# Five of the sixteen gate products moved from VectorE to GpSimd

## What was changed

VectorE leaves out the products of blocks 2 to 6. GpSimd makes them with one instruction of the same shape, each right ahead of the power of the block before: product k+1, then root(k). Products 0, 1 and 7 to 15 stay on VectorE. Waits, operands and the counter are the same.

```diff
@@ VectorE
             gate_mul(0)
             for k in range(NBLK):
-                if k + 1 < NBLK:
+                if k + 1 < NBLK and k + 1 not in POOL_PRODUCTS:
                     gate_mul(k + 1)
                 beside(k, 0)
                 moments(k)
@@ GpSimd
+            def gate_mul(k):
+                pool.wait_ge(S["c_gate"], NH * (k + 1))
+                pool.wait_ge(S["c_ytr"], NH * (k + 1))
+                rows, gates = (ap[:, at:at + NH * BLK] for ap, at in ((work, 3072 + NH * BLK * (k % 3)), (work, 1024 + NH * BLK * (k % 2))))
+                g.tensor_tensor(rows, rows, gates, ALU.mult).then_inc(S["c_mul"], 1)
+
@@
             for k in range(NBLK):
+                if k + 1 in POOL_PRODUCTS:
+                    gate_mul(k + 1)
                 root(k)
                 if k == WC:
                     row_numbers()
@@
+POOL_PRODUCTS = range(2, 7)
```

## The computation

```python
def _L0_attn_ref(x, ...):
    xp = x @ in_proj_w.T + in_proj_b
    x1, x2 = jnp.split(xp, 2, axis=-1)          # 256 columns each
    u = silu(conv1d(x1) + conv_b)               # causal, 4 taps, per channel
    x_ssm = scan(u)                             # 16 states per channel
    x_gated = x_ssm * silu(x2)                  # the product that the change is about
    return x_gated @ out_proj_w.T + out_proj_b

x = _layernorm(x + _L0_attn_ref(x, ...))
x = _layernorm(x + _L0_ffn_ref(x, ...))         # shared expert + best of 8 experts
```

## Baseline

| what | value |
|---|---|
| time, median of 3 executions | 426.78 us (425.35 to 428.10) |
| profiled execution, its own time | 428.12 us |
| span of that profile | 426.3 us |
| TensorE busy | 346.2 us (81%) |
| VectorE busy | 323.4 us (76%) |
| ScalarE busy | 252.2 us (59%) |
| GpSimd busy | 224.0 us (53%) |
| granted TensorE clock, mean | 0.935 |

### One profiled run, no edit

How to read it: one execution, slowest core, us unless ns; L and a number is a source line. 1 busy time by engine, 2 the same in 40 slices (tenths; PEclk the granted TensorE clock), 3 DMA queues, 4 the chain that set the end, 5 groups by cost and what they waited for, 6 DMA issues and landing times.

```text
span 426.3 us, 8358 instructions
## 1 busy us (share of the span) xinstructions
PE 346.2 (81%) x2621; PEld 255.4 (60%) x2621; DVE 323.4 (76%) x1078; ACT 252.2 (59%) x483; POOL 224.0 (53%) x230
## 2 busy tenths in 40 slices
PE   0857999909999979999896749799999999999600
PEld 0313433304444437687685539699999999999600
DVE  8899999973488778999997845847867867777820
ACT  1454999973555547989877536225565565656520
POOL 9425656654010000214678687877777745455671
PEclk9986999967999999999999988989999999999955
DMA  4013764408531002121121151133233222211110
GB/s 104 6 43 64 152 117 89 111 25 234 219 158 73 3 1 76 49 75 51 51 82 56 34 120 58 53 102 90 77 95 106 78 70 77 58 57 38 43 52 18
DMA packets 46972, 32.65 MB, mean 77 GB/s; under 512 B 26721, under 2 KB 39777, under 8 KB 46929
## 3 DMA queue, kind: packets, MB, share of 16 engines
q1 hardware_dynamic: 41168, 18.07, 18.4%
q0 software_dynamic: 5184, 13.78, 9.0%
q10 hardware_dynamic: 576, 0.27, 0.3%
HBM read 16.23 MB, written 13.77 MB: 70 GB/s over the span
## 4 chain that ended last, share of the span: by engine, by line
PE 35%; POOL 12%; DVE 7%; issue 4%; ACT 2%; DMA 1%; POOLq 0%; SPq 0%; DVEq 0%; ACTq 0%
PE bank L504 7%; PE bank L501 7%; PE bank L515 7%; PE bank L518 6%; POOL sorted_rows L1283 6%; POOL out L1303 3%; PE bank L446 2%; PE bank L426 2%; POOL kk L1262 2%; PE bank L491 2%; PE bank L444 1%; DVE work L882 1%; DVE stats L1044 1%; DVE work L874 1%; POOL t_reg L1267 1%
## 5 line engine op out<-in xcount | busy, mean ns | idle before, releaser
L1303 POOL DMA_INDIRECT out<-u_reg,e_reg x71 | 68.3, 962 | 41.8 <-ACT u_reg L693 31.5
L685 ACT ACTIVATE u_reg<-bank 128x512 f32<-128x512 f32 x71 | 42.3, 597 | 63.4 <-PE bank L504 61.7
L1283 POOL DMA_INDIRECT sorted_rows<-t_reg,slot x64 | 63.8, 998 | 18.9 <-issue 18.8
L1226 POOL TENSOR_TENSOR work<-work 128x512 f32<-128x512 f32 x32 | 41.1, 1305 | 31.6 <-DVE work L764 20.0
L1262 POOL TENSOR_TENSOR kk<-var_a,half_neg 128x4 f32<-128x4 f32 x16 | 16.5, 1031 | 70.2 <-DVE var_a L1053 70.1
L1113 DVE SCALAR_TENSOR_TENSOR u_reg<-e_reg,bank 128x128 f32<-128x128 f32 x71 | 24.5, 346 | 31.7 <-PE bank L518 27.7
L501 PE MATMUL bank<-u_reg 128*128 128x128 f32 x284 | 44.7, 281 | 3.3 <-ACT u_reg L679 3.3
L504 PE MATMUL bank<-u_reg 128*128 128x128 f32 x284 | 45.2, 283 | 2.2 <-DVE u_reg L1106 2.1
L515 PE MATMUL bank<-u_reg 128*128 128x128 f32 x284 | 43.7, 277 | 0.0
L518 PE MATMUL bank<-u_reg 128*128 128x128 f32 x284 | 43.4, 275 | 0.0
L342 PE MATMUL bank<-work,w_in 128*128 128x512 f32 x64 | 34.5, 665 | 9.3 <-DVE work L764 9.1
(11 more groups left out here) (194 smaller groups left out, 765.3 us busy)
## 6 DMA issues: line engine op xcount, KB each, us to landing
work<-xT SPq DMA_DIRECT2D x32, 256.0 KB, 3.1
sorted_rows<-o_reg POOLq DMA_DIRECT2D x6, 786.0 KB, 4.4
e_reg<-sorted_rows SPq DMA_DIRECT2D x71, 65.5 KB
out<-u_reg,e_reg POOLq DMA_INDIRECT x71, 2.2
t_reg<-t_reg SPq DMA_DIRECT2D x8, 128.0 KB, 3.4
work<-ew SPq DMA_DIRECT2D x8, 128.0 KB, 4.5
t_reg<-ew SPq DMA_DIRECT2D x1, 1024.0 KB, 9.1
sorted_rows<-t_reg,slot POOLq DMA_INDIRECT x64
```

Source lines behind the costliest of these rows:

```text
L685: af(hs[j % 4], bank[2 + j % 3][:, :], ACT.Silu).then_inc(S["d_act"], 1)
L1226: g.tensor_tensor(acc[k % 3][h], acc[k % 3][h], tmp[h], ALU.add).then_inc(S["a_add"], 1)
L1283: g.indirect_dma_start(sorted_rows, bass.IndirectOffsetOnAxis(ap=slot[:, t:t + 1], axis=0), z_rows[:, t, :], None).then_inc(S[f"scat{b}"], 16)
L1303: g.indirect_dma_start(out, bass.IndirectOffsetOnAxis(ap=zs[j % ZN][:, DM:DM + 1].bitcast(I32), axis=0), yt[j % YR], None).then_inc(S[f"d_ ...
```

## Timing with the edit

Run time stayed within half a per cent, up by 0.43%.

The kernel with the change took 428.57 us (427.01 to 429.95, 20 executions), the kernel before 426.03 us (425.32 to 429.17, 20 executions). The ratio of the executions is 1.0043, with a 95% interval of 1.0025 to 1.0061: slower by 0.43%, about 1.8 us. The executions of the kernel before fall in two groups, near 425.5 and near 428.3 us, so its median moves with their mix, the ratio says more than the medians do, and the profiled one, of 428.12 us, is of the upper group.

A forecast was written before the change was run, and what follows sets the result against it. TensorE was taken to set the pace from 168 to 192 us; of the 6.1 us taken from VectorE, 0.4 us was kept to the end: 426.78 - 0.4 = 426.4 us, range 424.6 to 428.4.

The forecast's parts named there:

- the shift of block 1 comes over 1 us earlier: VectorE's shift of block 1, for which ScalarE waited 0.37 us, comes over 1 us earlier, so TensorE gains 0.37 us.
- The slower way that was named: GpSimd's product beside VectorE takes 4 us or more; projections 2 and 6 start 0.5 to 1 us late: about 428.5 us.
- the 2.6 us estimated: One product on GpSimd, estimated from its half-width sums of 1.305 us; 13 us for all five.
- TensorE set the pace: From 168 to 192 us TensorE sets the pace; between 158 and 200 us it waits once 1.5 us, twice 0.65 us.
- GpSimd's idle time: GpSimd idles 2.9 to 5.4 us ahead of each power in these blocks, so products fit; powers at most some tenths late.
- ScalarE's wait of 0.37 us: ScalarE waited 0.37 us for VectorE's shift of block 1, and TensorE then for ScalarE; TensorE gains those 0.37 us.

## Review

### Why the prediction was wrong

The forecast was 426.4 us, a gain of 0.4, with a range that ended at 428.4; the change made the kernel 0.43% slower (ratio 1.0043, 95% interval 1.0025 to 1.0061).

**The main cause.** Small instructions of VectorE stood still beside the products that GpSimd now made, until each product had ended. For every block GpSimd raises the variance to a power, VectorE makes the shift from it (128 x 4 elements), and the shift is the last input of ScalarE's normalised rows; those free the banks in PSUM for TensorE's projection two blocks later. With the change, the shifts of blocks 0 and 1, 0.14 us each before, took 1.55 and 1.77 us, and both ended within 0.02 us of the product beside them. Counted from the first matmul of the third stage, in which the blocks are gated, projected, normalised and routed, the projection of block 2 came 0.99 us later than before ((171.29 - 155.14) - (170.02 - 154.86)) and that of block 3 came 1.91 us later ((177.59 - 155.14) - (175.40 - 154.86)); the first sorted row, with which the routed rows begin to go to memory, was 1.91 us late as well (53.08 us from the stage's start against 51.17). With a fill of the same length in place of each product, which occupies GpSimd for 2.39 us but reads nothing (and leaves blocks 2 to 6 ungated), the shifts took 0.14 to 0.15 us, the first sorted row came 2.32 us earlier than with the change (50.76 against 53.08 us), and the time could not be told from that of the kernel before (0.9989, 0.9966 to 1.0011).

**The step that failed: the shift of block 1 comes over 1 us earlier.** The forecast took VectorE's instructions to keep their lengths when GpSimd works beside them, and counted only what the product's removal frees. The product left VectorE, but the instruction in front of it, the shift, now ran into the product on GpSimd: the shift of block 1 ended 1.91 us later than before instead ((174.12 + 1.77 - 155.14) - (173.56 + 0.14 - 154.86)). The two were put together by the order of the program: the end of the power releases the shift on VectorE and lets the next product start on GpSimd, and the shifts of blocks 0 and 1 came 0.87 and 0.61 us behind the start of the product. In blocks 2 to 4 the product had to wait for ScalarE's gates, began 0.19 to 0.33 us behind the shift and left it alone.

**The slower way that was named was another one.** It thought of the two engines on the same memory, but of the product as the one that is slowed: products of 4 us or more, late for their projections. They took 2.35 to 2.41 us, less than the 2.6 us estimated, and each was done before its projection began: the product of block 2 ended at 169.57 us and projection 2 began at 171.29; the product of block 3 ended at 175.87 and projection 3 began at 177.59. That this way was priced at about 428.5 us, and the median came out at 428.57, is chance. With VectorE making all products and GpSimd making five extra ones for nobody, the kernel took 0.86% more time, although no product came from GpSimd.

**What was right.** TensorE set the pace, the products fitted into GpSimd's idle time, and the gain was there once the stops were taken away: with the fills in place of the products the shift of block 1 came 1.13 us earlier, ScalarE no longer waited for it, projection 3 came 0.49 us earlier and the first sorted row 51.17 - 50.76 = 0.41 us earlier than before; 0.4 had been forecast from ScalarE's wait of 0.37 us. The product of block 6 hit the first sum of the routing instead of a shift, a stop of 2.0 us at 188.8 us, and cost nothing more at the first sorted row: projection 3 was 1.91 us late before it, and the first sorted row was 1.91 us late behind it.

**It could have been read from the trace before.** In the first stage GpSimd multiplies beside VectorE, and two VectorE products of the same size there differ by a factor of two. Timeline before, VectorE and GpSimd:

```profile
15.78 1.22 DVE L748 TENSOR_TENSOR u_reg<-u_reg 128x1024 f32<-128x1024 f32 x1
15.82 4.99 POOL L1219 TENSOR_TENSOR u_reg<-u_reg,small 128x512 f32<-128x512 f32 x2 [5.00 <-ACT u_reg L549]
16.91 2.54 DVE L749 TENSOR_TENSOR u_reg<-u_reg 128x1024 f32<-128x1024 f32 x1
19.38 1.48 DVE L750 COPY u_reg<-u_reg 128x32 f32<-128x32 f32 x1
```

The first of them began ahead of GpSimd and took 1.22 us; the second came beside GpSimd's products and took 2.54; a copy of 32 columns took 1.48 us and ended with GpSimd's pair (19.38 + 1.48 = 20.86; 15.82 + 4.99 = 20.81). The mean of a group in the page hides such a thing; the longest instance of a short instruction shows it.

**What the rule says.** The Trainium skill's page SBUF — State Buffer, section "Who interferes with whom", states that a VectorE instruction with two SBUF inputs contends with a GpSimd instruction that reads SBUF and not with one that only writes it, and that the one issued second blocks fully until the first is done. The trace agrees: the shift and the first sum of the routing, which have two inputs in SBUF, took 1.55 to 2.32 us beside the product and 0.14 to 0.33 us beside the fill that only writes, while the logits, the instruction ahead of the shift, one of whose two inputs is in PSUM, started at 167.89 us inside a product and took no longer than before (two in 0.23 us). By that rule the shift, which starts under 1 us after GpSimd's product, had to be forecast to wait for the product's end.

**What stays open.** How the 1.91 us of the stage become 0.43% of the time is not shown step by step, and it differs between executions. In the profiled pair TensorE's last matmul ends at 401.0 us in both: 1.57 us of the delay were given back between 281 and 287 us alone, where the kernel before ran at the lower clock level behind a wait for sorted rows and the change did not. What the runs show is that the time went with the stops: without them 0.9989 (fills) and 0.9969 (products 4 and 5 alone, held back until the shift was done) of that of the kernel before, with more of them 1.0086 (five extra products). One run does not fit so well: with the three products that stop VectorE, those of blocks 2, 3 and 6, the first sorted row is as late as with all five (53.10 us), but the time was 1.0014 (0.9993 to 1.0036). Why executions of the kernel before took from 425.3 to 429.2 us was not shown.

### What to carry to other kernels

Before work is moved from VectorE to GpSimd, list which VectorE instructions will run beside it: one with two inputs in SBUF, or a TENSOR_SCALAR with one (both were held in these runs), can wait until GpSimd's instruction ends, so a short instruction on the chain pays for a long one beside it. Place the moved work where VectorE has only transposes, statistics or PSUM inputs to run: products 4 and 5 alone on GpSimd, held back until the shift was done, left the stage as long as before (51.19 against 51.17 us). Look for an event that releases both engines: here the power did, and the two met in blocks 0 and 1, while in blocks 2 to 4 a wait of the product for ScalarE kept it behind the shift.

### What the runs showed of the hardware

A TENSOR_SCALAR with one input stood still beside GpSimd too, both beside a product (128 x 20 elements, 2.33 us instead of 0.17) and beside a fill that reads nothing (1.94 us). The section "Who interferes with whom" of the Trainium skill's page SBUF — State Buffer has this as well: it lists tensor_scalar among the operations that can enter the modes with two ports and so can contend with GpSimd. The trace agrees with the two times just given.

Not every GpSimd instruction that reads SBUF stopped VectorE. Timeline of the kernel before, GpSimd and VectorE:

```profile
192.38 3.55 POOL L1267 TENSOR_TENSOR t_reg<-o_reg,half_pos 128x20 f32<-128x20 f32 x1
192.55 1.22 DVE L882 TENSOR_TENSOR work<-work 128x1024 f32<-128x1024 f32 x1
```

The power of 128 x 20 elements is recorded for 3.55 us, and a product of VectorE with two SBUF inputs that began 0.17 us after it took its usual 1.22 us. Beside the next such power (222.04 us, recorded for 3.54) a product at 222.32 us took 1.22 us and one of 128 x 8 elements at 224.86 took 0.16, so VectorE was held neither near its start nor near its end. The Trainium skill's page SBUF — State Buffer, section "SBUF: two separate sides", says that the one that starts first holds the shared ports for its whole instruction; here the measurement differs. Spans of GpSimd are rough in the records, and whether the power holds the ports only for its few reads is open.
